# The message weights folded into x once, in a gated graph layer

## The edit

x times `W_msg.T` is computed once at the beginning, in fp32, and takes x's place in the products with adj. For that x is loaded with four consecutive rows a partition, TensorE transposes it in groups of four, ScalarE copies the groups into `turned` in the order of columns that the pieces have, TensorE multiplies by `w_msg_t` into three PSUM banks, and ScalarE and VectorE split the product into high and low. The weights of the gates are loaded after the first rows of x and transposed in the first tile after piece 5. The message step of a tile is then one ScalarE operation, ReLU with bias from the sum into `ps_m`, and a rounding. On ScalarE that step moves from s == 2 to s == 3, and the layer norm's scaling from s == 15 into the first two pieces of the following tile, after their rounding. VectorE's statistics move from s == 14 to after s == 15, its `msg_low` from s == 6 to s == 5, and GpSimd's part from s == 13 to s == 14. At the end, the last rows are stored by two transfers on two queues in place of four on one. The diff, cut:

```diff
-    x_v = x.rearrange("(h b c) d -> h c b d", h=QUADS, c=LANES)
+    x_v = x.rearrange("(h q p r) d -> h q p r d", h=QUADS, q=QUARTERS, p=P)
...
+        turned_banks = (ps_r, ps_z)
+        fold_banks = (ps_n, ps_h, ps_m)
...
         def _(sp):
+            sp.dma_start(w_rows[:, W_MSG, :], w_msg).then_inc(w_msg_in, 16)
+            for q in range(QUARTERS):
+                load_x(q)
             load_half(0)
+            sp.wait_ge(xt_done, PER)
             load_half(1)
-            await_split()
+            sp.wait_ge(xt_done, PIECES)
             load_chunk(0, 1)
             load_rows(0)
+            sp.dma_start(w_rows[:, 0:3, :], w_ih.rearrange("(k e) d -> e k d", e=P)).then_inc(w_in, 16)
...
         def _(ve):
+            def split_low(s):
+                ps = fold_banks[s % FOLD_BANKS]
+                q, k = divmod(s, PER)
+                ve.wait_ge(x_high_done, s + 1)
+                nc.vector.tensor_tensor(x_low[:, s, :], ps[:, 0:SPLIT * D], x_high[:, s, :].bitcast(fp32), ALU.subtract)
...
-            for q in range(QUARTERS):
-                split_x(q)
-            prepare_weights()
+            for s in range(2 * PER):
+                split_low(s)
             for s in range(PIECES):
                 turn(0, s, True)
                 lows(0, s, True)
+                if s == 0:
+                    split_low(8)
+                if s == 1:
+                    for k in range(9, 12):
+                        split_low(k)
...
                     gru(t - 1, s)
                     early(t, s)
+                statistics(t - 1)
...
         def _(act):
+            def copy_turned(q):
+                columns = turned[:, q, :, :].rearrange("p k w -> p (k w)").rearrange("p (m h c r) -> p h r m c", h=QUADS,
+                                                                                    c=LANES // PER, r=PER)
+                for h in range(QUADS):
+                    n = q * QUADS + h
+                    act.wait_ge(x_turned, n + 1)
+                    nc.scalar.activation(columns[:, h], turned_banks[n % 2][:, :].rearrange("p (r m c) -> p r m c", r=PER,
+                                                                                          c=LANES // PER),
+                                         ACT.Copy).then_inc(xt_done, 1)
+
+            def split_high(first, last):
+                for s in range(first, last):
+                    q, k = divmod(s, PER)
+                    ps = fold_banks[s % FOLD_BANKS]
+                    act.wait_ge(x_folded, s + 1)
+                    if k == PER - 1:
+                        nc.scalar.activation(x_high_last[:, q, :], ps[:, SPLIT * D:], ACT.Copy)
+                    nc.scalar.activation(x_high[:, s, :], ps[:, 0:SPLIT * D], ACT.Copy).then_inc(x_high_done, 1)
...
-                if s == 2:
-                    copy_agg(u, odd)
+                if s == 3:
+                    act.wait_ge(piece_used, PIECES * (u + 1))
+                    if not isinstance(u, int) or u:
+                        act.wait_ge(normed, QUADS * u)
+                    nc.scalar.activation(ps_m[:, :], sums[odd][:, :], ACT.Relu,
+                                         bias=bias[:, B_MSG:B_MSG + 1]).then_inc(relu_done, 1)
...
+            copy_turned(0)
             load_half(1)
+            split_high(0, PER)
+            copy_turned(1)
+            copy_turned(2)
+            split_high(PER, 2 * PER)
+            copy_turned(3)
             load_chunk(0, 1)
+            split_high(2 * PER, 3 * PER)
             for s in range(PIECES):
                 next_chunk(0, s, False)
                 round_high(0, s, True)
                 copy_highs(0, s, True)
                 early(0, s)
+                if s == 0:
+                    split_high(3 * PER, PIECES)
+                if s == 6:
+                    prepare_weights()
...
                     t = pair + 1 - odd
-                    for s in range(PIECES):
+                    for s in range(HALVES, PIECES):
...
+                    for s in range(HALVES):
+                        round_high(t + 1, s, False)
+                        copy_highs(t + 1, s, False)
+                        norm(t - 1, s)
...
         def _(pe):
-                if s == 2:
-                    pe.wait_ge(agg_done, u + 1)
-                    if not isinstance(u, int) or u:
-                        pe.wait_ge(normed, QUADS * u)
-                    nc.tensor.matmul(ps_m[:, :], w_msg_t[:, :], agg, start=True, stop=True).then_inc(msg_mm, 1)
...
             def last_gru():
-                pe.wait_ge(normed, QUADS * LAST)
-                for c in range(HALVES):
-                    pe.wait_ge(agg_done, TILES + c)
-                    nc.tensor.matmul(end_msg[c][:, part(c)], w_msg_t[:, :], agg[:, part(c)],
-                                     start=True, stop=True).then_inc(msg_mm, 1)
...
+            def turn_x(q):
+                pe.wait_ge(x_in[q], 16 * QUADS)
+                for h in range(QUADS):
+                    n = q * QUADS + h
+                    if n >= 2:
+                        pe.wait_ge(xt_done, n - 1)
+                    for r in range(PER):
+                        last = nc.tensor.transpose(turned_banks[n % 2][:, r * P:(r + 1) * P], x_stage[:, n * PER + r, :],
+                                                   ident[:, :])
+                    last.then_inc(x_turned, 1)
+
+            def fold_x(q):
+                pe.wait_ge(xt_done, QUADS * (q + 1))
+                for k in range(PER):
+                    s = q * PER + k
+                    if s >= FOLD_BANKS:
+                        pe.wait_ge(x_done, s - FOLD_BANKS + 1)
+                    for b in range(PER):
+                        last = nc.tensor.matmul(fold_banks[s % FOLD_BANKS][:, b * D:(b + 1) * D],
+                                                turned[:, q, k, b * P:(b + 1) * P], w_msg_t[:, :], start=True, stop=True)
+                    last.then_inc(x_folded, 1)
...
-            for _k in range(WARM_UP):
-                last = nc.tensor.matmul(ps_z[:, :], ident[:, :],
-                                        w_rows[:, 0:PER, :].rearrange("p k d -> p (k d)"), start=True, stop=True)
...
+            turn_x(0)
+            fold_x(0)
+            turn_x(1)
+            turn_x(2)
+            fold_x(1)
+            turn_x(3)
+            fold_x(2)
+            fold_x(3)
             for s in range(PIECES):
                 products(0, s, 0, True)
                 if s:
                     low_products(0, s - 1, 0)
+                if s == 5:
+                    turn_weights()
```

More of the change, by code:

```diff
@@ L53, in gated_graph_layer @@
     HALF = COLS // 2
-    WARM_UP = 10
+    FOLD_BANKS = 3
     EPS = 1e-5
@@ L82, in part, with x_rows @@
         return slice(c * WIDTH, (c + 1) * WIDTH)
[L84 to L91, removed]
+    def x_rows(q, h):
+        return slice((q * QUADS + h) * PER, (q * QUADS + h + 1) * PER)
     def split_blocks(s):
@@ L160, in gated_graph_layer @@
         bias = sb("bias", [P, 7])
-        half_bias = sb("half_bias", [P, 3])
+        half_each = sb("half_each", [P, 7])
+        half_bias = sb("half_bias", [P, 2])
         sums = (bank("ps_even"), bank("ps_odd"))
@@ L178, in gated_graph_layer @@
         w_in = sem("w_in")
-        x_whole_done = sem("x_whole_done")
+        w_msg_in = sem("w_msg_in")
+        w_msg_turned = sem("w_msg_turned")
+        w_msg_done = sem("w_msg_done")
+        x_turned = sem("x_turned")
+        xt_done = sem("xt_done")
+        x_folded = sem("x_folded")
         x_high_done = sem("x_high_done")
-        x_low_done_ve = sem("x_low_done_ve")
-        x_low_done_pool = sem("x_low_done_pool")
+        x_done = sem("x_done")
         half_in = [sem(f"half_in{k}") for k in range(HALVES)]
-        warmed = sem("warmed")
         piece_turned = sem("piece_turned")
@@ L273, in store, with store_pair @@
                 sp.dma_start(out_v[u], y).then_inc(stored, 16)
[L275 to L288, removed]
+            def store_pair():
+                sp.wait_ge(normed_ve, len(VE_QUADS))
+                sp.dma_start(out_v[LAST, :, VE_QUADS[0]:VE_QUADS[-1] + 1],
+                             y[:, VE_QUADS[0]:VE_QUADS[-1] + 1, :]).then_inc(stored, 16)
+            sp.dma_start(w_rows[:, W_MSG, :], w_msg).then_inc(w_msg_in, 16)
+            for q in range(QUARTERS):
+                load_x(q)
             load_half(0)
+            sp.wait_ge(xt_done, PER)
             load_half(1)
-            await_split()
+            sp.wait_ge(xt_done, PIECES)
             load_chunk(0, 1)
             load_rows(0)
+            sp.dma_start(w_rows[:, 0:3, :], w_ih.rearrange("(k e) d -> e k d", e=P)).then_inc(w_in, 16)
+            sp.dma_start(w_rows[:, 3:6, :], w_hh.rearrange("(k e) d -> e k d", e=P)).then_inc(w_in, 16)
+            sp.dma_start(bias_rows[0:1, :], b_msg.rearrange("(k e) -> k e", k=1)).then_inc(w_in, 16)
+            sp.dma_start(bias_rows[1:4, :], b_ih.rearrange("(k e) -> k e", e=P)).then_inc(w_in, 16)
```

(130 more changed lines are left out.)

76 lines of the change are left out of this document (20 added, 56 removed).

## What the kernel has to compute

```python
agg = adj @ x
msg = relu(agg @ W_msg.T + b_msg)
gi, gh = msg @ W_ih.T + b_ih, x @ W_hh.T + b_hh
r = sigmoid(gi_r + gh_r); z = sigmoid(gi_z + gh_z)
n = tanh(gi_n + r * gh_n)
out = layernorm(x + (1 - z) * n + z * x)      # over the 128 features, eps 1e-5
```

## Where the time went without the edit

| | before |
|---|---|
| median of 3 runs | 899.68 us (897.87 to 900.25) |
| the profiled execution, its own time | 900.61 us |
| its span in the profile | 898.8 us |
| TensorE busy | 861.6 us (96%) |
| GpSimd busy | 785.2 us (87%) |
| VectorE busy | 784.6 us (87%) |
| ScalarE busy | 612.3 us (68%) |
| moved from and to memory | 281.68 MB, mean 313 GB/s |
| chain that ended last, TensorE's share | 77% |
| TensorE's first product of piece 0 | at 28.78 us |
| TensorE's first product of piece 4 (second chunk) | at 46.69 us |

### One profiled run, no edit

One profiled execution on the slowest core, in us unless ns is written; L12 is line 12 of the kernel. 1 busy time (PEld: TensorE's weight loads), 2 busy tenths in 40 slices (PEclk: granted clock), 3 DMA queues, 4 the chain that ended last, 5 costly groups with the idle time before them and its releaser, 6 DMA issues.

```text
span 898.8 us, 12427 instructions
## 1 busy us (share of the span) xinstructions
PE 861.6 (96%) x3372; PEld 624.9 (70%) x3372; DVE 784.6 (87%) x738; ACT 612.3 (68%) x647; POOL 785.2 (87%) x330
## 2 busy tenths in 40 slices
PE   4789999999999999999999999999999999999995
PEld 2457676777777777777777776777777777777774
DVE  4698798989989889898989989898998989899883
ACT  1366767777777777677767766777777677777772
POOL 3579889899999989999998999899899989989992
PEclk9999999999999999999999999999999999999998
DMA  9999999899999999999999999999999899999920
GB/s 259 353 353 341 303 316 342 298 335 318 330 330 355 330 300 342 329 318 335 333 342 314 326 337 300 338 351 340 319 334 320 296 349 335 337 315 338 330 72 24
DMA packets 151742, 281.68 MB, mean 313 GB/s; under 512 B 5032, under 2 KB 18735, under 8 KB 151727
## 3 DMA queue, kind: packets, MB, share of 16 engines
q1 hardware_dynamic: 78454, 144.98, 49.9%
q10 hardware_dynamic: 73272, 136.52, 45.5%
HBM read 277.29 MB, written 4.19 MB: 313 GB/s over the span
## 4 chain that ended last, share of the span: by engine, by line
PE 77%; DVE 7%; DMA 5%; issue 4%; ACT 3%; POOL 2%; ACTq 2%; DVEq 0%; POOLq 0%
PE ps_even L781 9%; PE ps_even L782 9%; PE ps_even L793 9%; PE ps_odd L781 9%; PE ps_odd L793 9%; PE ps_odd L782 8%; PE ps_even L776 8%; PE ps_odd L776 7%; DVE turned L348 4%; DMA raw<-in_adj 4%; ACT high L545 2%; POOL low L699 2%; DMA raw<-in_x 1%; DVE low L356 1%; PE ps_m L833 1%
## 5 line engine op out<-in xcount | busy, mean ns | idle before, releaser
L699 POOL TENSOR_TENSOR low<-turned,high 128x1024 fp32r<-128x1024 f32 (+1 forms) x256 | 753.9, 2964 | 81.6 <-ACT high L545 28.1
L348 DVE STREAM_TRANSPOSE turned<-raw 128x2048 f32<-128x2048 f32 x256 | 581.5, 2290 | 81.4 <-DMA raw<-in_adj 78.8
L545 ACT ACTIVATE high<-turned 128x1536 fp32r<-128x1536 f32 (+1 forms) x256 | 407.8, 1593 | 167.0 <-POOL low L699 73.1
L781 PE MATMUL ps_even<-high,x_low 128*128 128x512 f32 x384 | 192.1, 500 | 4.7 <-ACT high L545 4.7
L781 PE MATMUL ps_odd<-high,x_low 128*128 128x512 f32 x384 | 192.3, 501 | 3.1 <-ACT high L545 3.1
L555 ACT ACTIVATE ps_high<-high 128x512 f32<-128x512 f32 x192 | 115.7, 602 | 82.9 <-DVE low L356 75.9
L782 PE MATMUL ps_even<-high,x_high 128*128 128x512 f32 x384 | 151.2, 394 | 0.0
L782 PE MATMUL ps_odd<-high,x_high 128*128 128x512 f32 x384 | 151.0, 393 | 0.0
L356 DVE TENSOR_TENSOR low<-turned,ps_high 128x512 fp32r<-128x512 f32 x192 | 124.7, 649 | 1.8 <-ACT ps_high L555 1.8
L793 PE MATMUL ps_odd<-low,x_high 128*128 128x512 f32 x384 | 109.2, 393 | 1.2 <-POOL low L699 1.2
L793 PE MATMUL ps_even<-low,x_high 128*128 128x512 f32 x384 | 109.3, 392 | 0.1
(11 more groups left out here) (145 smaller groups left out, 603.4 us busy)
## 6 DMA issues: line engine op xcount, KB each, us to landing
raw<-in_adj SPq DMA_DIRECT2D x126, 1024.0 KB, 12.5
raw<-in_adj ACTq DMA_DIRECT2D x126, 1024.0 KB, 13.4
rows<-in_x SPq DMA_DIRECT2D x16, 256.0 KB, 11.0
out<-work SPq DMA_DIRECT2D x15, 256.0 KB, 9.3
raw<-in_x ACTq DMA_DIRECT2D x8, 256.0 KB, 10.0
raw<-in_x SPq DMA_DIRECT2D x8, 256.0 KB, 9.2
raw<-in_adj ACTq DMA_DIRECT2D x4, 512.0 KB, 13.8
raw<-in_adj SPq DMA_DIRECT2D x4, 512.0 KB, 13.3
```

Source lines behind the costliest of these rows:

```text
L348: nc.vector.transpose(dst, src).then_inc(piece_turned, 1)
L545: nc.scalar.activation(highs[s % HALVES][:, 0:n * ROWS], turned[:, s % RING, 0:n, :].rearrange("p b r -> p (b r)"), ACT.Copy).then_inc(hig ...
L699: nc.gpsimd.tensor_tensor(lows_of[s % HALVES][:, 0:n], turned[:, s % RING, :, :].rearrange("p b r -> p (b r)")[:, 0:n], highs[s % HALVES][ ...
L781: nc.tensor.matmul(ps[:, :], x_block(x_low, x_low_last, s, b), rhs, start=False, stop=False)
```

## Expected

The prediction took TensorE to bound the steady tiles, through its chain of waits from product to product. Tiles -12, end -2 and beginning +3 summed to -11 us, forecasting 888.5 us, range 881 to 896.

## Measured

The edit cost 2.7% of the run time.

The kernel after takes 923.27 us (median of 6 runs, 920.77 to 930.82), against 899.44 us before (6 runs): a ratio of 1.0269, 95% interval 1.024 to 1.0299. It is slower by 24 us where 11 us less were forecast. The profiled execution took 924.45 us, its span is 922.6 us.

The account below looks back on a forecast made before the run.

Parts of the forecast that it names:

- The moved scalings and statistics lie off the chain; their worth I put at zero.: Steps moved within each tile: claimed to lie off TensorE's chain of waits, so moving them changes the time by zero.
- I charge 3 us in all: Beginning: net cost of preparing x, delay mostly hidden, including 1 us for the weights' transpositions in the first tile: +3 us.
- the overlap: Beginning: second chunk asked for perhaps 4 us later, most of it hidden by x's larger packets and the first chunk's transfer.
- The rival named in the prediction: Beginning: TensorE at low clock strictly alternating with ScalarE, first pieces some 18 us later, 904 us; chance of slower 0.06.
- I count 12 of the 12.9: Tiles: removing the 0.86 us message product from 15 tiles takes 12.9 us off TensorE's chain, 12 of them counted.
- The reserve below TensorE: Steady tiles: GpSimd as next limit, about 4.6 us per 53 us stretch below TensorE; transfers should still feed shorter tiles.
- About 2 us: End: the sum's copy (0.39 us) and two message products (1.00 and 0.85 us) leave the chain, saving about 2 us.

## Looking back

### Why the prediction was wrong

**The main causes.** Two parts of the change, each dearer than the removal was worth, make it slower: the new beginning, which brings x through TensorE and ScalarE before the adjacency can flow, and the new order of the steps within a tile. With all else equal but the stores at the end, which go with the beginning here, the new beginning cost 20 us in the old order (912.3 us against 891.8 with the old beginning and no message product) and 16 to 17 in the new one (923.3 against 907.7 us; in ratios to the time before 1.0269 against 1.0080). The new order cost 15 to 16 us on the old beginning (907.7 against 891.8 us; 1.0080 against 0.9912) and 11 to 12 on the new one (923.3 against 912.3 us; 1.0269 against 1.0136). The removal of the product alone took 8 us off (891.8 us, 0.9912). In ratios, removal, then order, then beginning: -0.0088 + 0.0168 + 0.0189 = +0.0269.

**"The moved scalings and statistics lie off the chain; their worth I put at zero."** This is the step that failed worst in kind: the prediction put the moved steps at nothing, and the new order cost 11 to 16 us. They are off TensorE's chain, but they stand in the in-order programs of VectorE and ScalarE, which have the loads and TensorE's operands behind them. The order's cost has two halves:

- msg_low, the remainder of the message that VectorE takes after ScalarE's rounding, moved forward by one piece (6 to 5) while that rounding stayed at piece 4. VectorE then waited 15.4 us in 13 tiles for ScalarE, a wait that did not exist before. With that one number put back the wait was gone and the kernel took 917.8 us (1.0198, against 1.0269; the intervals overlap).
- The statistics behind piece 15 and the scalings at the next tile's start. With these put back too the kernel took 910.2 us (1.0109). The wait of VectorE for chunks is not longer with them moved but elsewhere: 27.0 us of it at piece 8 in 12 tiles with msg_low alone put back, against 9.4 with the statistics and scalings put back as well (in the kernel after itself 16.8, before 13.3). Piece 8 is just ahead of the gates, where ScalarE has two tanh in its program before the rounding of piece 10. There TensorE ran dry; the chain of after around piece 10 of one tile:

```profile
401.42 2.42 POOL low L720
403.83 0.67 ACT ps_n L616
404.51 1.41 ACT high L561
...
405.96 0.50 PE ps_even L784
```

TensorE's product at 405.96 us waits for ScalarE's rounding, which starts only when the tanh of the candidate is through. With msg_low, statistics and scalings put back, the waits of TensorE's weight loads for that rounding (150 to 850 us) fit this:

```profile
PEld ps_even L773 <- ACT high L560: 11.2, 20, 1.5
PEld ps_odd L773 <- ACT high L560: 10.2, 18, 1.2
```

21.4 us, where after had 60.3 (36.7 and 23.6). Counted by piece, the wait for piece 10's rounding holds 18.7 of the 60.3 us, once in each of 13 tiles, and 18.8 of 36.0 with msg_low alone put back; with the statistics and scalings put back too it holds 1.1. At piece 15, which VectorE in the old order transposes only behind the statistics, it is the other way: 9.8 us with them put back, 0.6 in after. So one wait went away, and a longer one came at the gates.

That the statistics alone, and not the scalings moved with them, shift VectorE's wait to piece 8 was not tried apart: moved behind piece 15, they no longer delay the request for the chunk of pieces 4 to 7, and the wait reappears at the next chunk. VectorE is then late with piece 8 and what follows, and ScalarE, which needs its results, is late with piece 10: in the tile above ScalarE had itself waited 1.38 us for VectorE, until 402.7 us. That reading is argued from the rows and not shown.

**"I charge 3 us in all" for the beginning.** Mis-sized by 13 to 17 us (16 to 20 measured); in the traces alone, TensorE's transposition of the first tile's state starts 14.5 us later (83.5 against 69.0). The 16 permuted copies of x were taken as 0.6 us each, from a plain copy; they measure 1.07 to 1.10 us. The request for the second chunk of adj came 5.2 us later and not 4, close to the forecast. What failed is the overlap, that most of this delay would be hidden by the larger packets of x and the shorter wait behind the first chunk: the transfers ran dry from 26 to 31 us, and the third chunk, whose request waits for four transposed pieces and so for the whole chain of x (44.1 us against 37.8), landed another 7 us later than its request explains. VectorE began with it at 70.1 us and not at 56.6: 13.5 of the 14.5 us. The rival named in the prediction, a strict alternation of TensorE (at its low clock) and ScalarE worth 18 us, comes near in size, and the alternation is in the trace; the clock is not. The granted clock read 1.00 from 5 to 45 us; only in the first quarter of x did four transpositions take 1.13 us, later 0.65 us and the four products of a piece 0.89 us. So it was ScalarE's copies, the handing over between the engines and then the late loads. The rival's 904 us did not count the new order.

**"I count 12 of the 12.9" in the tiles.** Right in direction, too large: left out alone in the old kernel, the product gave back 7.3 us in 15 tiles. The reserve below TensorE was read from busy time, 48.38 of 53 us on GpSimd and 47.73 on VectorE; the rows of the waits before, with 59.6 us (150 to 850 us) of VectorE's time lost to two buffers' loads, say that the next limit was nearer. With the product left out TensorE's weight loads waited 23.2 us for ScalarE's rounding in place of 11.8; which wait bound the tile then was not tried apart. **"About 2 us" at the end** held: 2.4 us with the product left out; in after, the end was as long as before (36.3 against 36.5 us), and 33.8 us with the old order put back.

**What stays open.** How the beginning's cost divides between late requests, loads whose two halves come one after the other, and the weights' small packets. Asking for the second chunk on both queues at once gave 1.0142, the weights ahead of the first chunk 1.0208, both together 1.0222, with intervals that overlap; only the first has all its executions (911.3 to 916.9 us) below those of after (920.8 us and more). With both edits the third chunk came 7.7 us earlier and the fourth at the same time as in the kernel after (82.0 and 81.7 us).

### What to carry to other kernels

Work off the critical chain was not free here, because other work stood behind it in its engine's program: before a step moves, look at what it waits for at the new place, and at which load request and which operand come after it. Preparation done once is dear when the first loads wait for it; here its cost stood in the time at which the third chunk landed, not the first. Unburdening an engine that was busy all the time gave 7.3 us in the tiles where 12.9 were taken out: what the other engines wait for bounds the gain, and it is read from their waits and not from their busy shares.

### What the runs showed of the hardware

**A load of half the partitions on one queue moved about six tenths of what both halves on two queues did.** SyncE's queue (q1) carries partitions 0 to 63 of each chunk of adj, ScalarE's (q10) 64 to 127. Bytes by queue, in stretches with one queue active (after, 32 to 36 us, then 44 to 48 us):

```profile
DMA packets 455, 0.93 MB, mean 232 GB/s; under 512 B 2, under 2 KB 2, under 8 KB 455
...
q10 hardware_dynamic: 455, 0.93, 101.9%
```

```profile
DMA packets 424, 0.86 MB, mean 216 GB/s; under 512 B 3, under 2 KB 3, under 8 KB 424
...
q1 hardware_dynamic: 424, 0.86, 106.5%
```

and with both (before, 39 to 43 us):

```profile
DMA packets 742, 1.46 MB, mean 364 GB/s; under 512 B 31, under 2 KB 31, under 8 KB 742
...
q1 hardware_dynamic: 371, 0.73, 53.2%
q10 hardware_dynamic: 371, 0.73, 53.0%
```

The share of the engines' time is about 100% in all three, so a full share does not say that the transfers are at their limit. In after the two requests for the second chunk were 1.1 us apart (30.4 and 31.5 us), and the later queue moved nearly nothing until about 37 us.

It is not a limit of the queue. From 49.3 to 49.9 us of after SyncE's queue is again nearly alone, with the end of its half chunk and then rows of x that go to all 128 partitions:

```profile
DMA packets 258, 0.20 MB, mean 339 GB/s; under 512 B 15, under 2 KB 220, under 8 KB 256
...
q1 hardware_dynamic: 256, 0.18, 97.7%
```

Its 0.18 MB in 0.6 us are about 300 GB/s. So the low rate goes with the half of the partitions, or with what that half reads, and not with the one queue. The Trainium skill, page "DMA: Bandwidth & Descriptors", section "Issuing engines are not separate DMA queues", says that starting transfers on several engines saves only the time to initiate them. The stretches of 216 to 232 GB/s look like the opposite, but they change queue and partitions together and do not test it; the short stretch does not speak against it.

**A ScalarE copy of 128x512 fp32 from PSUM that scatters its columns took 1.07 to 1.10 us**, a plain one into PSUM 0.60, and one from PSUM to SBUF that keeps the order of columns (the rounding of the state, after) 0.58:

```profile
L589 ACT ACTIVATE state_high<-ps_h x16: 579/583/586, 90.2 to 894.8; 128x512 fp32r<-128x512 f32 x16
```

The Trainium skill, page "SBUF — State Buffer", section "Specifications (TRN2)", has SBUF lines of 16 bytes and a penalty for each access that goes to a new one; here consecutive elements are written 16 bytes apart (`c` has a step of four fp32). The times agree with that in direction.
